# A decoder's last block: norm inside the quantisation, last tiles in another order, identity products in two waits

## The edit

The last block's norm (kind "F") writes no `XN` any more: its quantisation subtracts the mean and applies the mask in one DVE instruction for each tile, and multiplies the inverse root in later, into the row maximum and into the scaling. DVE itself waits for its statistics there. The steps of tiles 4 to 7 stand in another order from unit 67 on. For tiles 6 and 7 the rescaling moves from ACT to DVE and the residual sum from POOL to DVE; the sum and the rounding of tile 6 run on POOL. PE multiplies the identity by itself 8 times ahead of the first transposition, 8 times ahead of tile 7's `f_xt`, and 10 times ahead of its `f_t`. The results are overwritten by the step that follows. Left out of the diff are the two tables that list the steps of POOL and DVE.

```diff
--- before.py
+++ after.py
@@ -206,14 +206,13 @@
     at(65, ("f_product", 5), ("f_scale", 4), ("f_rescale", 4), ("f_xt", last, 0))
     at(66, ("f_exponent", 4), ("f_sum", 4), ("f_sel", last, 0), ("f_scale", 5), ("f_rescale", 5))
     at(67, ("f_g", 6, 0), ("f_u", 6, 0), ("f_round", 4), ("f_t", 4), ("f_exponent", 5), ("f_sum", 5), ("f_g", 6, 1),
-       ("f_u", 6, 1), ("f_silu", 6))
-    at(68, ("f_y", 4), ("f_round", 5), ("f_t", 5), ("f_product", 6), ("f_add", 4))
-    at(69, *[("f_quant", last, part, 1) for part in range(4)], ("f_xt", last, 1), ("f_y", 5), ("f_scale", 6),
-       ("f_rescale", 6), ("f_add", 5))
-    at(70, ("f_sel", last, 1), ("f_exponent", 6), ("f_sum", 6))
-    at(71, ("f_g", 7, 0), ("f_g", 7, 1), ("f_u", 7, 0), ("f_u", 7, 1), ("f_round", 6), ("f_silu", 7), ("f_t", 6),
-       ("f_product", 7), ("f_scale", 7), ("f_y", 6), ("f_rescale", 7), ("f_exponent", 7), ("f_sum", 7), ("f_round", 7),
-       ("f_add", 6), ("f_t", 7), ("f_y", 7), ("f_add", 7))
+       ("f_silu", 6), ("f_u", 6, 1), ("f_y", 4), ("f_round", 5), ("f_product", 6))
+    at(68, ("f_add", 4), ("f_quant", last, 0, 1), ("f_t", 5), ("f_quant", last, 1, 1), ("f_quant", last, 2, 1),
+       ("f_quant", last, 3, 1), ("f_y", 5), ("f_xt", last, 1), ("f_scale", 6), ("f_rescale", 6), ("f_sel", last, 1),
+       ("f_exponent", 6), ("f_sum", 6), ("f_round", 6), ("f_add", 5))
+    at(69, ("f_g", 7, 0), ("f_g", 7, 1), ("f_silu", 7), ("f_u", 7, 0), ("f_u", 7, 1), ("f_t", 6), ("f_product", 7),
+       ("f_scale", 7), ("f_rescale", 7), ("f_exponent", 7), ("f_sum", 7), ("f_round", 7), ("f_y", 6), ("f_add", 6),
+       ("f_t", 7), ("f_y", 7), ("f_add", 7))
 
     def latent(L):
 
@@ -257,14 +256,12 @@
             if i >= 22 and (i - 22) % H == 0 and (i - 22) // H < whole:
                 add("x_out", L, (i - 22) // H, 1)
                 add("norm", nxt, (i - 22) // H)
-            if i >= 23 and (i - 23) % H == 0 and (i - 23) // H < whole:
+            if L == 0 and i >= 23 and (i - 23) % H == 0 and (i - 23) // H < whole:
                 add("scale", nxt, (i - 23) // H)
             for t in range(TB):
                 if L == 1 and i == n - H + 12 + 8 * t:
                     add("x_out", L, NB - 1, t)
                     add("norm", nxt, NB - 1, t)
-                if L == 1 and i == n - H + 13 + 8 * t:
-                    add("scale", nxt, NB - 1, t)
             if i < n and i % H == 3 and i // H + 1 < NB:
                 add("kv_turn", L, i // H + 1)
             if L == 0 and i >= 23 and (i - 22) // H < NB - 1:
@@ -636,7 +633,9 @@
         f_exponents = sem("f_exponents")
         f_summed = sem("f_summed")
         f_rounded = sem("f_rounded")
+        last_rounded = sem("last_rounded")
         x_done = sem("x_done")
+        last_done = sem("last_done")
         r_ready = sem("r_ready")
         m_loaded = sem("m_loaded")
         m_inv_loaded = sem("m_inv_loaded")
@@ -764,7 +763,7 @@
                     .then_inc(out_stored, 16)
             for t in range(TB):
                 m = TB * (NB - 1) + t
-                sp.wait_ge(x_done, m + 1)
+                sp.wait_ge(last_done, t + 1)
                 sp.dma_start(out[NB - 1, t * P:(t + 1) * P, :], X[:, m, :]).then_inc(out_stored, 16)
             sp.wait_ge(out_stored, 16 * (NB + 1))
 
@@ -864,13 +863,22 @@
 
             def f_sum(e):
                 n = e[1]
-                if n >= TB * (NB - 1):
+                if n == NT - 1:
                     return
                 pool.wait_ge(f_exponents, n + 1)
                 pool.tensor_tensor(f_T[n % 3], f_T[n % 3], f_E[n % 3], ALU.add).then_inc(f_summed, 1)
 
+            def f_round(e):
+                n = e[1]
+                if n == NT - 2:
+                    pool.wait_ge(f_summed, n + 1)
+                    full(pool, ("f_t", n - 2))
+                    pool.tensor_tensor(f_TQ[:, n % 2, :], f_T[n % 3], f_E[n % 3], ALU.subtract).then_inc(f_rounded, 1)
+
             def f_add(e):
                 n = e[1]
+                if n >= TB * (NB - 1):
+                    return
                 taken(pool, ("f_y", n))
                 pool.tensor_tensor(X[:, n, :], X[:, n, :], f_Y[:, n % 2, :], ALU.add).then_inc(x_done, 1)
 
@@ -884,7 +892,7 @@
                                    by_map(a_r, i)[:, :, 0].unsqueeze(2).to_broadcast([P, 2, S]), ALU.mult)\
                     .then_inc(a_scaled, 1)
 
             for e in steps:
                 if e[0] == "norm":
                     norm(e)
@@ -1193,8 +1203,13 @@
                     dve.wait_ge(x_loaded[b], 16)
                 for t in tiles:
                     link(dve.bn_stats(stats[:, n % 2, t, :], X[:, TB * b + t, :]))
-                    dve.bn_aggr(mv[:, n % 2, t, :], stats[:, n % 2, t, :]).then_inc(norm_stats, 1) \
-                        if t == tiles[-1] else link(dve.bn_aggr(mv[:, n % 2, t, :], stats[:, n % 2, t, :]))
+                    if kind == "F" and t == tiles[-1]:
+                        dve.bn_aggr(mv[:, n % 2, t, :], stats[:, n % 2, t, :]).then_inc(norm_stats, 1)
+                        dve.wait_ge(norm_stats, n + 1)
+                    elif t == tiles[-1]:
+                        dve.bn_aggr(mv[:, n % 2, t, :], stats[:, n % 2, t, :]).then_inc(norm_stats, 1)
+                    else:
+                        link(dve.bn_aggr(mv[:, n % 2, t, :], stats[:, n % 2, t, :]))
 
             def scale(e):
                 _, kind, b, *one = e
@@ -1560,19 +1575,21 @@
                 tiles = one or range(TB)
                 ts, ns = slice(tiles[0], tiles[-1] + 1), slice(TB * b + tiles[0], TB * b + tiles[-1] + 1)
                 v, x = f_X[:, b % 2, ts], f_Xt[:, ts]
+                n = norm_no[("F", b, *one)]
                 if part == 0:
-                    if one:
-                        dve.wait_ge(normed, TB * norm_no[("F", b, 0)] + one[0] + 1)
-                    else:
-                        dve.wait_ge(normed, TB * (norm_no[("F", b)] + 1))
-                    link(dve.tensor_tensor(v, XN[:, ns, :], w_mask.unsqueeze(1).to_broadcast([P, len(tiles), D]),
-                                           ALU.mult))
+                    for t in tiles:
+                        link(dve.scalar_tensor_tensor(out=f_X[:, b % 2, t], in0=X[:, TB * b + t, :],
+                                                      scalar=mv[:, n % 2, t, 0:1], in1=w_mask, op0=ALU.subtract,
+                                                      op1=ALU.mult))
                     link(dve.tensor_reduce(f_s[:, 0, 0, ns], v, AX.X, ALU.max, apply_absolute_value=True))
                 elif part == 1:
+                    dve.wait_ge(norm_rstd, n + 1)
+                    link(dve.tensor_tensor(f_s[:, 0, 0, ns], f_s[:, 0, 0, ns], rstd[:, n % 2, 1, ts], ALU.mult))
                     link(over_range(f_s[:, 0], ns.start, len(tiles), f_s[:, 0, 0, ns]))
                     for t in tiles:
                         at = f_X[:, b % 2, t]
-                        link(dve.tensor_scalar(at, at, f_s[:, 0, 2, TB * b + t:TB * b + t + 1], None, ALU.mult))
+                        link(dve.tensor_scalar(at, at, rstd[:, n % 2, 1, t:t + 1],
+                                               f_s[:, 0, 2, TB * b + t:TB * b + t + 1], ALU.mult, ALU.mult))
                 elif part == 2:
                     exponents(v, x)
                 else:
@@ -1618,9 +1635,16 @@
 
             def f_sum(e):
                 n = e[1]
+                if n == NT - 1:
+                    dve.wait_ge(f_exponents, n + 1)
+                    link(dve.tensor_tensor(f_T[n % 3], f_T[n % 3], f_E[n % 3], ALU.add))
+
+            def f_rescale(e):
+                n = e[1]
                 if n >= TB * (NB - 1):
-                    dve.wait_ge(f_exponents, n + 1)
-                    dve.tensor_tensor(f_T[n % 3], f_T[n % 3], f_E[n % 3], ALU.add).then_inc(f_summed, 1)
+                    dve.wait_ge(f_inverse, n + 1)
+                    dve.tensor_scalar(f_T[n % 3], f_T[n % 3], f_s[:, 1, 2, n:n + 1], None, ALU.mult)\
+                        .then_inc(f_scaled, 1)
 
             def f_exponent(e):
                 n = e[1]
@@ -1630,12 +1654,22 @@
                 dve.tensor_scalar(f_E[n % 3], f_E[n % 3], FP8_NORMAL, FP8_ROUND, ALU.max, ALU.mult)\
                     .then_inc(f_exponents, 1)
 
+            def f_add(e):
+                n = e[1]
+                if n >= TB * (NB - 1):
+                    taken(dve, ("f_y", n))
+                    dve.tensor_tensor(X[:, n, :], X[:, n, :], f_Y[:, n % 2, :], ALU.add).then_inc(last_done, 1)
+
             def f_round(e):
                 n = e[1]
-                dve.wait_ge(f_summed, n + 1)
+                if n == NT - 2:
+                    return
+                if n < NT - 1:
+                    dve.wait_ge(f_summed, n + 1)
                 if n >= 2:
                     full(dve, ("f_t", n - 2))
-                dve.tensor_tensor(f_TQ[:, n % 2, :], f_T[n % 3], f_E[n % 3], ALU.subtract).then_inc(f_rounded, 1)
```

(30 more changed lines are left out.)

## What the kernel has to compute

```python
def _layernorm(x, eps=1e-05):
    return (x - mean(x)) / sqrt(var(x) + eps)

def _reorder_quantize_x(x, idx):
    scale = max(abs(x)) / (448.0 * 6.0)
    xr = (x / scale)[:, idx]
    scale_x = max(abs(xr), axis=1) / 448.0
    return fp8(xr / scale_x), scale_x, scale

qx, sx, sc = _reorder_quantize_x(layernorm(x), up_idx)
g = qlinear(qx, sx, sc, w_gate, up_idx)[:, down_idx]
u = qlinear(qx, sx, sc, w_up, up_idx)[:, down_idx]
t = silu(g) * u                                   # 704 wide
qt, st, sct = _reorder_quantize_x(t, down_idx)
out = x + qlinear(qt, st, sct, w_down, down_idx)
```

## The kernel as it stood

| What | Value |
|---|---|
| time, median of 3 runs | 1372.36 us (1366.02 to 1374.15) |
| the profiled execution: time, span | 1371.67 us, 1369.9 us |
| busy: PE, DVE, ACT, POOL | 93%, 63%, 54%, 19% of the span |
| chain that ended last: PE, DVE, ACT, issue | 73%, 11%, 10%, 4% |
| PE busy in 0 to 20 us | 11.01 us |
| PE busy in 1320 to 1340, 1340 to 1350, 1350 to 1360, 1360 to 1370 us | 13.45, 2.92, 5.00, 2.49 us |
| DVE busy in the same four stretches | 11.75, 7.07, 7.84, 2.99 us |

### One profiled run, no edit

One profiled execution on the slowest core, in us unless ns is written; L12 is line 12 of the kernel. 1 busy time (PEld: TensorE's weight loads), 2 busy tenths in 40 slices (PEclk: granted clock), 3 DMA queues, 4 the chain that ended last, 5 costly groups with the idle time before them and its releaser, 6 DMA issues.

```text
span 1369.9 us, 21021 instructions
## 1 busy us (share of the span) xinstructions
PE 1274.6 (93%) x7622; PEld 881.0 (64%) x7622; DVE 863.7 (63%) x1800; ACT 740.5 (54%) x1912; POOL 254.8 (19%) x284
## 2 busy tenths in 40 slices
PE   6999998899999999899999998999999999999884
PEld 4666765456565658677777777888565655655552
DVE  4787785666757653466546457544666676775665
ACT  3888786775767653111111122222777578677771
POOL 4333332001000001402000013212212112231221
PEclk9999999999999999999999999999999999999995
DMA  6013003000000000111113003011000000000000
GB/s 247 1 71 118 5 1 145 0 1 1 1 1 1 1 1 0 43 41 62 41 41 149 1 0 154 0 70 70 0 1 1 1 1 1 1 1 1 9 9 16
DMA packets 11924, 44.97 MB, mean 33 GB/s; under 512 B 4512, under 2 KB 7328, under 8 KB 9392
## 3 DMA queue, kind: packets, MB, share of 16 engines
q1 hardware_dynamic: 10384, 41.39, 8.0%
q0 software_dynamic: 1008, 2.17, 0.6%
q10 hardware_dynamic: 432, 0.07, 0.0%
HBM read 42.58 MB, written 1.05 MB: 32 GB/s over the span
## 4 chain that ended last, share of the span: by engine, by line
PE 73%; DVE 11%; ACT 10%; issue 4%; POOL 1%; DMA 1%; POOLq 0%; DVEq 0%; ACTq 0%
PE banks L1665 34%; PE banks L1850 8%; PE banks L1834 8%; PE banks L1825 7%; PE banks L1961 4%; ACT work L987 3%; PE banks L1719 2%; ACT work L946 2%; DVE a_nm L1235 2%; ACT work L1135 1%; PE banks L1964 1%; DVE x_nm L1271 1%; ACT work L995 1%; PE banks L1773 1%; DVE work L1255 1%
## 5 line engine op out<-in xcount | busy, mean ns | idle before, releaser
L995 ACT ACTIVATE work<-banks 128x512 f32<-128x512 f32 x256 | 140.7, 594 | 128.1 <-PE banks L1834 127.0
L987 ACT ACTIVATE work<-banks,x_nm 128x512 f32<-128x512 f32 x256 | 173.8, 690 | 28.1 <-DVE x_nm L1271 27.8
L1834 PEld LDWEIGHTS banks<-ident,work 128*128 128x128 f32 x1024 | 109.9, 141 | 114.8 <-issue 88.0
L1271 DVE TENSOR_REDUCE x_nm<-banks 128x2 f32<-128x1024 f32 x128 | 155.9, 1219 | 44.0 <-PE banks L1825 43.1
L1834 PE MATMUL banks<-ident,work 128*128 128x128 f32 x1024 | 144.9, 282 | 15.4 <-ACT work L977 4.4
L1665 PE MATMUL banks<-XT,fold 128*128 128x256 f32 x608 | 151.6, 385 | 1.9 <-ACT work L977 0.9
L1825 PE MATMUL banks<-side,work 64*128 64x512 f32 x512 | 144.9, 641 | 1.8 <-ACT work L987 1.1
L946 ACT ACTIVATE work<-banks,a_nm 128x256 f32<-128x256 f32 x256 | 119.1, 497 | 20.0 <-DVE a_nm L1235 17.7
L1850 PE MATMUL banks<-work,kvr 128*64 128x256 f32 (+1 forms) x1152 | 127.4, 364 | 2.3 <-DVE work L1291 1.2
L1665 PEld LDWEIGHTS banks<-XT,fold 128*128 128x128 f32 x608 | 108.0, 190 | 25.5 <-issue 12.2
L901 POOL TENSOR_TENSOR work<-work 128x512 f32<-128x512 f32 x64 | 68.0, 1063 | 253.5 <-DVE work L1470 253.5
(11 more groups left out here) (223 smaller groups left out, 2144.2 us busy)
## 6 DMA issues: line engine op xcount, KB each, us to landing
staged<-in_chunks SPq DMA_DIRECT2D x8, 2304.0 KB, 9.1
staged<-in_m_experts SPq DMA_DIRECT2D x8, 1344.0 KB, 5.9
work<-in_d_w SPq DMA_DIRECT2D x2, 1024.0 KB, 11.5
X<-in_x SPq DMA_DIRECT2D x4, 256.0 KB, 4.4
work<-in_d_win SPq DMA_DIRECT2D x1, 1024.0 KB, 8.1
out_x<-X SPq DMA_DIRECT2D x3, 256.0 KB, 2.1
work<-in_a_wq SPq DMA_DIRECT2D x1, 512.0 KB, 4.2
work<-in_a_wk SPq DMA_DIRECT2D x1, 512.0 KB, 6.8
```

The lines of the kernel that those rows point to most:

```text
L987: ins = act.activation(x_P[:, i % 3, a, :], view(scores, 2, LC)[:, a, :], ACT.Exp, bias=x_nm[:, i % 4, a:a + 1], accum_out=x_rs[:, i % 4, ...
L995: free(act.activation(turned(i, a), view(e, LT, P), ACT.Copy), e)
L1271: dve.tensor_reduce(x_nm[:, i % 4, :], view(e, 2, LC), AX.X, ALU.max, negate=True)\
L1834: ins = pe.transpose(view(e, LT, P)[:, k], x_P[:, i % 3, a, k * P:(k + 1) * P], ident[:, :])
```

## Forecast, written ahead of the run

PE was taken to bound most of the span, and one chain of a single tile over DVE, PE and ACT the tail. About 5 us in the tail and 1 at the start gave 1372.4 - 6 = 1366 us, between 1359 and 1371.5.

## On the chip

About level: a run takes 0.28% less time than it did.

The changed kernel takes 1366.22 us in the median (20 runs, 1362.88 to 1372.25), the kernel before 1370.13 us beside it (20 runs, 1365.93 to 1374.56). The ratio is 0.9972, 95% interval 0.9960 to 0.9984: 3.9 us less, between 2.2 and 5.5. The profiled execution took 1366.12 us, with a span of 1364.3.

A forecast was written before the change was run, and what follows sets the result against it.

The forecast's parts named there:

- Eight identity products are few, I count 1 us: At the start: eight identity products bring a somewhat earlier clock rise, worth 1 us.
- The change leaves that stretch as it is: Most of the span, where PE is the limit: unchanged; the change acts only in about 20 us at start, 30 at end.
- PE is the limit: Over most of the span, outside the start and the tail, PE was taken to set the time.
- Tail: about 5 us: End of the kernel: tile 7's rounding ends 6 us earlier, 1 to 2 given back, clock may save 1; about 5 us.
- the 1.4 us for tile 4's down product: On PE, tile 4's down product stands ahead of the cross-attention's last output and delays it 1.4 us.
- the copy's 0.8 and the passes' 2: Tail: scaled copy (0.8 us) and other tiles' passes (about 2) leave tile 7's chain; inverse root hides behind the quantisation.
- the gate and up products start 3.3 us earlier: Tail, tile 7: with tile 5's down product out of the way and ACT free of rescaling, about 3.3 us earlier.
- If the identity products raise it, the last two PE steps save another 1 us: Tail, clock at 0.50: ten identity products (2.7 us at the slow rate) may raise it, saving 1 us.
- The strongest way to the other side: Clock stays low; identity products (2.7 and 2.2 us) and 1.4 us delay land on the chain, POOL's rounding holds PE: about 1375.

## Review

### Why the prediction was right, and which of its terms were not

The prediction was 1366 us, a range of 1359 to 1371.5, and a time within 1% of before; measured are 1366.22 us, 3.9 less than before. The direction and the main source of the gain, the tail, were right. That the time came out at 1366 to the microsecond is luck: the prediction took 6 us off 1372.4, the median of three runs, while the kernel before took 1370.13 in twenty runs and the change was worth 3.9. The parts were less well foreseen: one was three times as large as expected, and a loss was not foreseen at all.

**The main cause.** The tail, from tile 7's residual sum to the end, fell from 30.7 to 25.5 us in the profiled executions, and lay between 24.3 and 25.7 in all six kernels that have its new order. It fell by more, by 6.4 to 24.3 us, where the identity products in it were left out: so the gain is that of the order, of the norm folded into tile 7's quantisation and of the rescaling and sums on DVE, not of the clock. Four of the 6.4 us lie ahead of tile 7's gate and up products, two of them because ACT no longer has tile 6's rescaling ahead of tile 7's input. The identity products at the start add some 3 us. Against that, folding the norm in costs 1.6 us in the middle of the kernel and the new order 1.5 us just ahead of the tail. That makes 5.3 + 3.3 - 1.6 - 1.5 = 5.5 us, at the upper end of what was measured (2.2 to 5.5). Part of what is between may be the clock: three of four traces with the norm folded in for all tiles had a stretch at half clock in the loop that cost 1.4 us (99.3 us for a batch instead of 97.9), and none of the four others. By the mean granted clocks (0.981 to 0.987) a trace has 34 to 51 us at half clock in all, the tail included, at other places in each; what they do to a median was not isolated.

**"Eight identity products are few, I count 1 us" (at the start): mis-sized.** Three comparisons of kernels with and without them, all else equal, give 1.9, 4.2 and 3.7 us, 3.3 on average; each alone is uncertain by some 3 us, their mean by some 2. The traces point the same way: the first transposition of attention weights starts at 20.4 to 22.7 us in five executions with them (mean 21.0) and at 22.6 to 27.5 in three without (mean 24.3). But half of that difference is the one late rise in the kernel before; without it 1.7 us are left, so how far above the 1 us the gain lies stays open. The prediction set eight products against the 16 us for which PE had run slowly; but they stand in an idle stretch, cost nothing there, and with them PE was fast from some time between 7.4 and 13.8 us instead of between 13.6 and 24. The Trainium skill, TensorE: Matmul & The Clock Gate, Part 1, says that the number of slow matmuls at the start differs from run to run of the same kernel; the traces here agree, with 13.6, 13.8 and 24 us for three that begin alike.

**"The change leaves that stretch as it is" (the loop): wrong.** With the norm folded in, one DVE pass of 0.69 us became two of 1.36 us together right ahead of a score maximum that PE depends on. The score maximum behind them came 0.67 us late, and the two batches concerned took 93.8 and 97.9 us instead of 93.1 and 97.0. With the norm folded in for tiles 6 and 7 only they took 93.1 and 97.0 again, and the time was 0.9957 of before instead of 0.9972 (the intervals, 0.9938 to 0.9976 and 0.9960 to 0.9984, overlap; the trace is the better evidence). DVE had a share of 63% and did less work in all (862.3 us instead of 863.7); what counted was the slot. The step that failed was to read from "PE is the limit" that a longer step of another engine could not delay PE there.

**"Tail: about 5 us": right in its steps, somewhat large as a sum.** It was to hold the 1.4 us for tile 4's down product; the trace has 1.5 for that, ahead of the residual sum, and 5.3 behind it, so 3.8 in all. The first quantisation came out shorter, as said, but by 1.6 us (its result was ready 5.0 us after the residual sum instead of 6.7) and not by the copy's 0.8 and the passes' 2: the inverse root was not hidden whole, for DVE waited 0.38 us for it and then took 0.60 us to multiply it in. Nor did the gate and up products start 3.3 us earlier: they started 10.8 us after the residual sum instead of 11.5. The eight identity products, priced as if they ended in time, stood on the chain in full, from 1344.4 to 1348.0 us, because the switch of banks ahead of them waits for tile 5's dequantised sum, which the new order had put behind the quantisation. With the eight alone left out, gate and up start 7.6 us after the residual sum, about as much earlier as was foreseen, and the tail is 1.1 us shorter.

**"If the identity products raise it, the last two PE steps save another 1 us": the clock rose, and nothing was left of it.** The last transposition and product took 0.62 and 0.92 us instead of 0.94 and 1.55, as said. But ten identity products took 4.1 us, not 2.7, and the transposition behind them started 0.5 us after the rounding that they were to bridge. The price of 0.27 us each is that of one slow pass (four passes of the first transposition took 1.09 us), and a float32 product is two of them in the profile: eight are x16, ten are x20. In the two kernels with the norm folded in for tiles 6 and 7 only, the ten took 2.47 us and ended ahead of the rounding, and the tail was no shorter (25.4 and 25.5 us). Without any identity product in the tail every PE step there was slow, and the tail took 24.3 us; with the ten alone it took 24.4. How the tail's gain divides among the order, the fold for the last tile and the move of rescaling and sums to DVE was read from rows, as said above, and not tried one by one.

**The strongest way to the other side** had the identity products on the chain and the clock low, for 1375 us. Its first half happened in part: the eight and the 1.5 us of tile 4's down product stood on the chain. What kept the time below was the rest of the tail's gain, the gain at the start, and 2.1 of the eight's 3.2 us that came back: 1.2 through the clock, as gate and up took 1.35 us instead of 2.50, and 0.9 because DVE's product, coming later, no longer ran beside POOL's rounding (0.89 us instead of 1.81).

### What to carry to other kernels

Filling a wait of TensorE pays where the wait is certain to be longer than the filling: at the start, ahead of the first input, it cost nothing and brought about 3 us, while in the tail eight of the same instructions started 0.5 us after the input that they were to bridge was ready, stood on the chain for 3.6 us, and the tail was 1.2 us shorter without any. Before moving work off one critical chain, look at what waits directly behind its new slot: a pass of 0.7 us more in a tight slot of the loop cost 0.7 to 0.9 us a batch, and the scaled copy saved in a slack slot gave none of it back. Where the expected sum is a quarter of a per cent and an execution varies by as much, read steady stretches between two fixed steps in the traces, for medians of a dozen runs can't tell such parts from one another.

### What the runs showed of the hardware

TensorE was slow at the start for very different times in executions that begin alike: the eight passes behind the first transposition took 3.75 us in the changed kernel and 1.97 in the four others that have the same identity products ahead of it.

A DVE instruction can be held by one of POOL. With the rounding of tile 6 on POOL (1348.2 to 1349.9 us in the changed kernel without the eight identity products in the tail), DVE's product of two SBUF tiles took 1.81 us instead of 0.89, and again 1.81 in the kernel without any identity product in the tail, where the two overlapped in the same way. The multiplication of the inverse root into tile 7's row maximum, of two SBUF tiles as well, took 0.60 us in the changed kernel and ended with POOL's residual sum of tile 5; in the loop it took 0.16. A scalar step on two columns took 1.14 us instead of 0.17 and ended when POOL's sum did, as these rows of the changed kernel's timeline show:

```profile
1092.84 1.27 POOL L909 TENSOR_TENSOR work<-work 128x512 f32<-128x512 f32 x1 [4.40 <-DVE work L1485]
1092.99 1.14 DVE L1490 TENSOR_SCALAR f_s<-f_s 128x2 f32<-128x2 f32 x1
```

The Trainium skill, SBUF — State Buffer, Who interferes with whom, says that the two engines share a pair of ports, that whoever starts first holds it for the whole instruction, and that DVE instructions with two SBUF inputs, or in some fast modes, are those that contend with POOL. The product and the multiplication agree; whether the step on two columns runs in such a mode no run here shows.
